# The second message layer's sums in three passes, the degrees of the first graph from lane additions, and the next convolution begun with twelve tiles

## What was changed

The sum for m = 1 is made in three passes, of 4, 2 and 1 blocks. The projections of blocks that are already out, and their norms, are put between the source tiles of the later passes. The combining, the layer norm and the activations go in three parts (14, 6 and 5 tiles), and the last two parts are handled inside the first pass of the convolution `in`, whose products and sums begin when the first twelve tiles are transposed. Degrees come from two places: for source tiles 0 to 9 from 250 small products on TensorE in the first layer (130 at its 15th tile, 120 at its end), for the 15 others from 14 additions of whole rows on VectorE (9 in one stretch, 5 in another) and 25 small products. Two of the three passes are evicted by ScalarE, the load of x is issued behind the degrees, and some buffers move.

```diff
-        EARLY = 4
-        LN_PARTS = ((0, 12), (12, TILES))
-        LN_LATE = 10
+        AGG_PASSES = ((0, 4), (4, 6), (6, BLOCKS))
+        LN_PARTS = ((0, 14), (14, 20), (20, TILES))
+        PROJECT_BANKS = (0, 1, 2, 3, 0, 1, 2, 3, 4, 5, 0, 1, 2)
+        PROJECT_FREED = (0, 0, 0, 0, 2, 4, 6, 8, 0, 0, 10, 12, 14)
+        PROJECT_AT = ({4: (0,), 6: (1,), 9: (2,), 11: (3,), 14: (4,), 16: (5,), 18: (6,)}, {9: (7,), 12: (8,), 15: (9,)})
+        NORMS_AT = (8, 18)
+        ROWS_FIRST = (2, 3, 1)
+        DEGREES_AT, TURN_DEGREES_AT = 22, 2
+        TURNED_FIRST = 3
+        TURN_BANKS_2 = (4, 5, 3, 7, 4, 5, 6)
+        TURNED_BEFORE = (1, 2, 3, 4, 5, 6, 7)
+        TURN_LAST_AT = {3: 10, 4: 10, 5: 15, 6: 15}
+        PRODUCTS_AT = {11: 3, 14: 4, 18: 5, 20: 6}
+        LANES_FIRST = 10
+        ROWS_EARLY = 9
...
+        COLUMN_TILES = 10
+        EARLY_COLUMNS = 13
+        EARLY_COL = 32
...
+            def sum_lanes(t0, t1):
+
+                lanes = lane_degrees[:, 0:COLS]
+                for t in range(t0, t1):
+                    of = adj[:, COLUMN_TILES * PAD:COLUMN_TILES * PAD + COLS] if t == COLUMN_TILES + 1 else lanes
+                    step(nc.vector.tensor_tensor(lanes, of, adj[:, t * PAD:t * PAD + COLS], ALU.add))
+                if t1 == TILES:
+                    nc.vector.memset(lane_degrees[:, COLS:PAD], 0.0).then_inc(lanes_summed, 1)
+
+            def early_degrees():
+
+                d, kept, deg = dcol[:, 0, 0, :], dcol[:, 0, 1, :], tiny[:, 10, :]
+                dve.wait_ge(deg_ready, 1)
+                step(nc.vector.tensor_copy(deg, psum[:, 7, EARLY_COL:EARLY_COL + TILES]))
+                step(nc.vector.tensor_tensor(deg, deg, psum[:, 7, 0:TILES], ALU.add))
+                step(nc.vector.tensor_scalar(deg, deg, 1.0 / COUNT, 1.0, ALU.mult, ALU.max))
+                rsqrt(d, deg, tiny[:, 11, :])
+                nc.vector.tensor_tensor(d, d, kept, ALU.mult).then_inc(dk_ready, 1)
+                blocks_of(1, 0, 4, first_agg(agg1t[:, 0, :]))
+                sum_lanes(COLUMN_TILES + LANES_FIRST, TILES)
+                blocks_of(1, 4, BLOCKS, first_agg(agg1t[:, 0, :]))
+                early_degrees()
+
+                def take_blocks():
+
+                    dve.wait_ge(agg_half, 4 + 1)
+                    for b in range(*AGG_PASSES[0]):
+                        first_agg(agg1t[:, 1, :])(b).then_inc(blocks_out, 1)
...
+                def agg_factors(n):
+
+                    t0, t1 = LN_PARTS[n]
+                    inv, other, total, half = (tiny[:, k, t0:t1] for k in (5, 6, 7, 11))
+                    dve.wait_ge(norm_ready, 3 + n)
+                    step(v.tensor_copy(total, psum[:, NORMS_BANK[n], NORMS_COL + t0:NORMS_COL + t1]))
+                    step(v.tensor_scalar(other, total, 1e-30, None, ALU.max))
+                    rsqrt(inv, other, half)
+                    step(v.tensor_scalar(inv, inv, 1e12, None, ALU.min))
+                    step(v.tensor_scalar(inv, inv, scales[:, 1:2], None, ALU.mult))
+                    step(v.tensor_tensor(inv, inv, norm1[:, t0:t1], ALU.mult))
+
+                def combine(g):
+
+                    t0, n = GROUPS2[g]
+                    dve.wait_ge(rows_taken, g + 1)
+                    for t in range(t0, t0 + n):
+                        v.scalar_tensor_tensor(tiles(out1)[:, t, :], project_slot(g, 0, n)[:, t - t0, :], tiny[:, 5, t:t + 1],
+                                               own_ring[:, g % OWN_RING, t - t0, :], ALU.mult, ALU.add).then_inc(proj_done, 1)
+
+                def combine_part(n):
+
+                    t0, t1 = LN_PARTS[n]
+                    g0, g1 = t0 // 2, -(-t1 // 2)
+                    for g in range(g0, g0 + ROWS_FIRST[n]):
+                        take_rows(g)
+                    agg_factors(n)
                     for g in range(g0, g1):
-                        if EARLY <= g + 1 < len(GROUPS2):
+                        if g0 + ROWS_FIRST[n] <= g + 1 < g1:
                             take_rows(g + 1)
-                        t0, n = GROUPS2[g]
-                        dve.wait_ge(rows_taken, g + 1)
-                        for t in range(t0, t0 + n):
-                            v.scalar_tensor_tensor(tiles(out1)[:, t, :], project_slot(g, 0, n)[:, t - t0, :], factor[:, t:t + 1], own_rows[:, t, :],
-                                                   ALU.mult, ALU.add).then_inc(proj_done, 1)
+                        combine(g)
...
+                take_blocks()
+                add_squares(0)
+                dve.wait_ge(dk_turned, 1)
+                v.tensor_copy(dk_rows_early, psum[0:2 * TILES, 7, P:2 * P]).then_inc(dkrows_ready, 1)
+                combine_part(0)
                 dve.wait_ge(x_again, 2 * DMA)
                 add_x(0)
-                combine(LN_PARTS[1][0] // 2, LN_LATE)
+                add_squares(1)
                 scale_rows(0)
-                combine(LN_LATE, len(GROUPS2))
-                add_x(1)
-                scale_rows(1)
+                combine_part(1)
+                add_squares(2)
+                combine_part(2)
+                return add_x, scale_rows
...
                     norm1 = first_layer()
+                    packed_masks()
+                    sum_lanes(COLUMN_TILES + 1, COLUMN_TILES + LANES_FIRST)
...
+                        if i == 0 and t == 8:
+                            add_x(1)
+                        if i == 0 and t == 12:
+                            scale_rows(1)
+                            add_x(2)
+                        if i == 0 and t == 16:
+                            scale_rows(2)
...
+                def take_blocks(n):
+
+                    act.wait_ge(agg_half, 4 + n + 1)
+                    for b in range(*AGG_PASSES[n]):
+                        act.wait_ge(squares_added, b - 2)
+                        nc.scalar.activation(new_squares[:, b % 3, :], psum[:, b, 0:BLOCK], ACT.Square, scale=1.0 / (UNIT_SCALE * COUNT)).then_inc(sq_ready, 1)
+                        nc.scalar.activation(agg1t[:, 1, b * BLOCK:(b + 1) * BLOCK], psum[:, b, 0:BLOCK], ACT.Copy,
+                                             scale=1.0 / (UNIT_SCALE * COUNT)).then_inc(blocks_out, 1)
...
+                block_squares()
                 unit_squares(0)
+                take_blocks(1)
                 center_squares(0)
+                second_rows(0, 0, ROWS_EARLY)
+                take_blocks(2)
+                second_rows(0, ROWS_EARLY, LN_PARTS[0][1])
                 unit_squares(1)
-                second_rows(0)
-                center_squares(1)
-                second_rows(1)
-                for g, (t0, n) in enumerate(GROUPS4):
-                    act.wait_ge(h2_turned, g + 1)
-                    nc.scalar.activation(nodes_t[:, t0 * P:(t0 + n) * P], psum[:, g % 4, 0:n * P], ACT.Copy).then_inc(h2t_ready, 1)
+                for g in range(TURNED_FIRST):
+                    keep_turned(g)
...
+                        if i == 0 and t == 8:
+                            unit_squares(2)
+                        if i == 0 and t == 12:
+                            center_squares(1)
+                            second_rows(1, *LN_PARTS[1])
+                            keep_turned(3)
+                            center_squares(2)
+                        if i == 0 and t % 4 == 0 and t >= 16:
+                            keep_turned(t // 4)
+                        if i == 0 and t == 16:
+                            second_rows(2, *LN_PARTS[2])
...
-                    for d in range(TILES):
-                        for t in range(TILES):
-                            last = pe.matmul(psum[:, 7, d:d + 1], adj[:, t * PAD + d * P:t * PAD + (d + 1) * P], kept16[:, t:t + 1],
-                                             start=(t == 0), stop=(t == TILES - 1))
-                    last.then_inc(deg_ready, 1)
...
+                def part_norms(n):
+
+                    t0, t1 = LN_PARTS[n]
+                    pe.wait_ge(squares_added, AGG_PASSES[n][1])
+                    pe.wait_ge(dkrows_ready, 1)
+                    for t in range(t0, t1):
+                        last = pe.matmul(psum[:, NORMS_BANK[n], NORMS_COL + t:NORMS_COL + t + 1], agg_squares[:, t * P:(t + 1) * P], ones[:, 0:1],
+                                         start=True, stop=True)
+                    last.then_inc(norm_ready, 1)
+
+                def sum_degrees():
+
+                    pe.wait_ge(lanes_summed, 1)
+                    for t in range(TILES):
+                        last = pe.matmul(psum[:, 7, t:t + 1], lane_degrees[:, t * P:(t + 1) * P], ones_col[:], start=True, stop=True)
+                    last.then_inc(deg_ready, 1)
+
+                for n, (b0, b1) in enumerate(AGG_PASSES):
+                    pe.wait_ge(blocks_out, BLOCKS + (4 if n == 0 else BLOCKS))
+                    for t in range(TILES):
+                        if n == 0 and t == DEGREES_AT:
+                            sum_degrees()
```

(152 more changed lines are left out.)

41 lines of the change are left out of this document (18 added, 23 removed).

## The program it belongs to

```python
def _priv_conv(h, src, dst, n, Wl, bl, Wr, scale):          # L0, used twice, 128 -> 256 -> 128
    xn = _l2norm(h)
    agg = segment_sum(xn[src], dst, num_segments=n)
    h_norm = norm(h, axis=-1, keepdims=True)
    out = _l2norm(agg) * h_norm * scale
    out = out @ Wl + bl + h @ Wr
    return _l2norm(out)

def gcn_conv(x, W, b, src, dst, mask, n):                   # L1: in, down, bottom, up, out
    h = x @ W
    deg = 1.0 + segment_sum(mask, dst, num_segments=n)
    dinv = rsqrt(deg)
    norm = dinv[src] * dinv[dst] * mask
    agg = segment_sum(h[src] * norm[:, None], dst, num_segments=n)
    return agg + h * (1.0 / deg)[:, None] + b

h = maximum(_layernorm(x), 0);  x = x + L0(h, edges)
h = maximum(_layernorm(x), 0);  x = x + L1(h, edges)
```

## The kernel as it stood

| what | before |
|---|---|
| median of 3 runs | 1123.99 us (1118.6 to 1125.58) |
| the profiled execution: its own time, its span | 1122.16 us, 1120.4 us |
| mean granted TensorE clock | 0.922 |
| TensorE busy | 934.1 us (83%), 7347 products |
| VectorE busy | 572.7 us (51%) |
| ScalarE busy | 395.5 us (35%) |
| chain that ended last, by engine | PE 54%; DVE 33%; ACT 5%; DMA 4% |
| VectorE comparison of 128x3072 bf16 (L1024), one | 1783 ns |

### One profiled run, no edit

One profiled execution on the slowest core, in us unless ns is written; L12 is line 12 of the kernel. 1 busy time (PEld: TensorE's weight loads), 2 busy tenths in 40 slices (PEclk: granted clock), 3 DMA queues, 4 the chain that ended last, 5 costly groups with the idle time before them and its releaser, 6 DMA issues.

```text
span 1120.4 us, 17869 instructions
## 1 busy us (share of the span) xinstructions
PE 934.1 (83%) x7347; PEld 606.6 (54%) x7347; DVE 572.7 (51%) x1630; ACT 395.5 (35%) x869; POOL 69.5 (6%) x91
## 2 busy tenths in 40 slices
PE   0446999998799999979999988888976785678997
PEld 0335767766455556966455555566534443444654
DVE  4799999986931011652120257456452653445222
ACT  1538999982561000372010031445204401220300
POOL 2100000000000000000000000522005200020000
PEclk9769999999899999859999999998998696889999
DMA  6430000007900000011000001774014200140002
GB/s 188 141 84 1 1 2 1 2 1 301 406 27 1 1 1 1 1 62 59 1 1 1 1 1 44 259 208 163 1 33 132 65 1 1 30 176 31 31 1 59
DMA packets 42595, 70.63 MB, mean 63 GB/s; under 512 B 3631, under 2 KB 30530, under 8 KB 41993
## 3 DMA queue, kind: packets, MB, share of 16 engines
q1 hardware_dynamic: 34418, 48.41, 12.7%
q0 software_dynamic: 4176, 17.86, 5.0%
q10 hardware_dynamic: 3910, 3.12, 1.1%
HBM read 33.08 MB, written 41.09 MB: 66 GB/s over the span
## 4 chain that ended last, share of the span: by engine, by line
PE 54%; DVE 33%; ACT 5%; DMA 4%; issue 3%; POOL 1%; ACTq 0%; DVEq 0%; POOLq 0%; SPq 0%
PE psum L2821 24%; PE psum L2281 12%; DVE region L1031 7%; DVE region L1024 6%; PE psum L2589 4%; PE psum L2186 2%; PE psum L2783 2%; DVE region L1538 2%; DMA half_table<-region 2%; POOL region L786 1%; DMA nodebuf<-in_x 1%; PE psum L2365 1%; PE psum L2803 1%; PE psum L2211 1%; DVE region L1272 1%
## 5 line engine op out<-in xcount | busy, mean ns | idle before, releaser
L2821 PE MATMUL psum<-adj,region 128*128 128x448 fp8e4 x1050 | 201.7, 352 | 0.0
L2821 PEld LDWEIGHTS psum<-adj,region 128*128 128x128 f16 x1050 | 102.6, 98 | 92.7
L2281 PE MATMUL psum<-adj,region 128*128 128x448 fp8e4 x700 | 135.7, 355 | 3.1 <-DVE region L1265 3.1
L2211 PE MATMUL psum<-region 128*128 128x200 bf16 (+2 forms) x1176 | 110.0, 228 | 21.5 <-DVE region L1031 21.3
L2211 PEld LDWEIGHTS psum<-region 128*128 128x128 bf16 x1176 | 92.6, 99 | 55.7 <-DVE region L1031 31.3
L2281 PEld LDWEIGHTS psum<-adj,region 128*128 128x128 f16 x700 | 68.9, 98 | 66.9 <-issue 5.5
L2821 PE MATMUL psum<-region 128*128 128x448 fp8e4 (+2 forms) x426 | 82.2, 354 | 13.9 <-DVE region L1731 13.9
L1883 ACT ACTIVATE adj<-psum 128x400 fp8e4<-128x400 f32 x196 | 86.6, 518 | 19.4 <-PE psum L2215 18.9
L1031 DVE TENSOR_TENSOR region<-iota_key,region 128x1200 bf16<-128x1200 bf16 x147 | 93.1, 711 | 0.0
L2186 PE MATMUL psum<-adj,region 128*128 128x448 fp8e4 x350 | 92.1, 356 | 0.0
L1024 DVE TENSOR_TENSOR region<-iota_lo,region 128x3072 bf16<-128x3072 bf16 x49 | 87.4, 1783 | 0.3 <-PE psum L2215 0.2
(11 more groups left out here) (352 smaller groups left out, 1214.8 us busy)
## 6 DMA issues: line engine op xcount, KB each, us to landing
both_table<-adj SPq DMA_DIRECT2D x1, 10000.0 KB, 28.1
adj_table<-adj SPq DMA_DIRECT2D x1, 10000.0 KB, 53.5
edge_table<-edges SPq DMA_DIRECT2D x1, 4656.0 KB
region<-dk_dram SPq DMA_DIRECT2D x2, 1568.0 KB, 8.7
adj_table<-region SPq DMA_DIRECT2D x1, 2704.0 KB, 8.9
half_table<-region SPq DMA_DIRECT2D x2, 832.0 KB, 7.0
both_table<-region SPq DMA_DIRECT2D x1, 1650.0 KB, 8.7
xs_dram<-nodebuf SPq DMA_DIRECT2D x1, 1600.0 KB, 5.5
```

The costliest lines, as they stand in the source:

```text
L2211: pe.matmul(psum[:, q % BUILD_BANKS, i * KEYS + k0:i * KEYS + k1], hot_lo[:, r, c, j, :, i], hot_key[:, r, c, j, k0:k1, i], start=(n == 0) ...
L2281: last = pe.matmul(psum[:, b, 0:BLOCK], weight(t, k), adj[:, t * PAD + b * BLOCK:t * PAD + (b + 1) * BLOCK], start=(t == 0 and k == 0), st ...
L2821: last = pe.matmul(psum[:, b, 0:width], here[:, t, k, :], rows, start=(t == 0 and k == 0), stop=(t == n_src - 1 and k == 1))
```

## On the chip

The edit saved 2.6% of the run time.

The changed kernel took 1092.6 us (median of 10 runs, 1089.12 to 1095.59), the kernel before 1122.11 us (10 runs beside them): a ratio of 0.9744, 95% interval 0.9722 to 0.9766, or 29.5 us less. I had forecast 1102 us and 1093 to 1111, counted from the 1123.99 us that the kernel before had taken until then. The profiled executions differ by 1120.4 - 1089.2 = 31.2 us of span.

The account below looks back on a forecast made before the run. The prediction took TensorE to bound the kernel between the second message layer's last sum and the convolution's first. Its terms, 16.7 - 1.5 + 8 + 7 - 4.5 - 4 = about 22 us less, gave 1102 us, range 1093 to 1111.

Parts of the forecast that it names:

- Three things leave that path: On TensorE between message layer and convolution: degree products (16.7 us) and idle (about 8) go, remaining work speeds up (about 7).
- I put about 1.5 us for what is left: In the first layer, the 250 small products replacing the 625 degree products still cost TensorE about 1.5 us.
- The idle of about 8 us goes too: Between the second message layer's last sum and the convolution's first, TensorE's idle time of about 8 us disappears.
- a wait for norms, factors and combining, about 4.5 us: After the last pass of the m = 1 sum, a new wait adds about 4.5 us.
- stalls of about 4 us inside the convolution's first pass: There, ScalarE's squares of the last part stand before tiles TensorE wants, adding about 4 us.
- The remaining work runs nearer full clock between sums: Projections, norms, transposes and weight products on TensorE, placed between sums, get about 7 us shorter.
- The 14 row additions need 2 to 3.5 us each: On VectorE, the row additions for the degrees take 28 to 49 us in all.
- evictions would hardly be late: On VectorE, 28 to 49 us of additions, against 29 us idle in 303 to 347 alone, should hardly delay evictions.

Follow-up runs that it names:

- 625 in a block: The changed kernel with all 625 degree products on TensorE before source tile 22, without row additions or early products: 1108.25 us, ratio 0.9904.

## Afterwards

### Why the prediction had the direction right and the gain too small

**The main cause.** Between the message layer's sums and the convolution's, the kernel before ran a serial chain over VectorE and ScalarE (463.9 to 501.5 us) that no large sum covered. The change lays that chain under sums: its first part under the second and third pass of the m = 1 sum, the rest under the convolution's first pass, which starts with twelve tiles. With that, TensorE has 1.07 us of idle time left before the convolution, where it had 8.0, and its own work becomes the path; so it counts that 0.6 us of degree products stand where 16.5 us stood. Starting the convolution only when all tiles are ready, everything else as in the changed kernel, took 1112.66 us, a ratio to the kernel before of 0.9931 against 0.9744: the early start carries 21 of the 29 us, given the rest of the change.

**"Three things leave that path", first the degree products, 16.7 us.** This step failed in its reasoning, and with it the first sentence of the prediction, that TensorE bounds the kernel there; its number came out by luck. The products were not on the path: TensorE was busy with them while the chain of waits ran over VectorE and ScalarE. With the new way to the degrees alone in the kernel before, the time was 1120.47 us against 1120.41 (ratio 1.0003, 0.998 to 1.0025), and TensorE waited 9.96 and 10.36 us for ScalarE instead. With everything else of the change and the 625 products kept on TensorE between the sums, the time was 1105.94 us (ratio 0.9873), 14.5 us over the changed kernel by the ratios. The degree products are worth about 0 before the pipelining and 14.5 us after it. The sum was right because both were made together. I read "TensorE is busy" as "TensorE bounds"; the chain of waits of the kernel before holds no product of TensorE from 463.9 to 501.5 us.

**"I put about 1.5 us for what is left" of the degrees.** 0.6 us for the 25 products, 0.1 for the transpose. The 250 early ones cost nothing: 130 ran from 281.4 us in a hole of 3.27 us that TensorE had while it waited for VectorE, 120 from 299.5 us in one of 3.06 us, and the first sum started at 302.75 us, 302.90 before.

**"The idle of about 8 us goes too", and "a wait for norms, factors and combining, about 4.5 us".** The 8.0 us went. The new wait was mis-sized: 1.07 us, for ScalarE's squares and copy of the last block of sums. Norms, factors and combining of the last five tiles are hidden behind three groups of projections, the transposes of tiles that are ready, and the weight products. I had counted their latency and set too little of that work against it.

**And "stalls of about 4 us inside the convolution's first pass".** There were almost none: in 476.3 to 523 us TensorE was busy for 45.4 of 46.7 us, and 1.19 of the rest is a wait at its end, for VectorE's work on the finished pass, which the kernel before has too. ScalarE did have the squares of the last part in front of the tiles that TensorE wanted, as I said, but they ended in time. These two mis-sized terms, 3.4 and 4 us, make up nearly all of what the forecast of 22 us lacks against the 29.5 us measured (31.1 in the profiled executions). With the degree products left aside, the other terms of the forecast come to 8 + 7 - 4.5 - 4 = 6.5 us; the run that keeps the 625 products on TensorE gained 14.2 us (ratio 0.9873).

**"The remaining work runs nearer full clock between sums", about 7 us.** Right, and somewhat small: projections, norms, transposes and the pass's weight products came from 46.3 to 37.5 us (24.5 + 8.3 + 5.9 + 7.6 against 23.5 + 5.4 + 2.8 + 5.8), 8.8 us for the same products; the sums around them were 0.75 us longer. The granted clock was 0.64 in the stretch with the norms and 0.50 in the one with the transposes before. After, it was 0.97 over 414 to 465 us, which hold the projections and most norms, and 1.00 from there on; one fall is left, to 0.81 in 427 to 432 us behind the 28 norms, where 16 projections took 2.73 us from start to start instead of 1.78.

**"The 14 row additions need 2 to 3.5 us each".** They took 3.42 us each, and the claim that evictions would hardly be late came true by a narrow margin. VectorE in the changed kernel (L1191 are the additions, L1092 the evictions of the first four blocks of m = 0):

```profile
339.93 3.42 DVE L1191 TENSOR_TENSOR nodebuf<-adj 128x3136 f16<-128x3136 fp8e4 x1
343.38 27.64 DVE L1191 TENSOR_TENSOR nodebuf<-nodebuf,adj 128x3136 f16<-128x3136 f16 x8
...
371.40 2.22 DVE L1092 TENSOR_SCALAR region<-psum 128x448 f32<-128x448 f32 x4
373.54 3.42 DVE L1191 TENSOR_TENSOR nodebuf<-nodebuf,adj 128x3136 f16<-128x3136 f16 x1
```

The evictions end at 373.6 us and TensorE needs the banks at 374.27 us. The other five additions, 17 us, stand behind them; in front of them they would, as an estimate from these rows (371.1 + 17.1 + 2.2 = 390.4 against 374.3 us), have made TensorE wait some 16 us; that was not tried. The Trainium skill, page "VectorE: DVE Perf Modes", section "What auto-detection actually checks", has the faster mode of a two-source operation only where every tensor is 16-bit. The rows agree: with an fp8 operand an element took 3.42 us / 3136 = 1.09 ns, against 1.783 us / 3072 = 0.58 ns for the all-bf16 comparison of this kernel.

### What to carry to other kernels

Before a long group of small instructions is priced, see whether the chain of waits goes through it: beside a chain of other engines it is worth nothing (here 0 of 16.5 us), and it gets nearly its full price back (14.5 us of the 15.9 that were taken out) as soon as that chain is covered. So cover the chain first, and then count each product. A serial chain of normalisations is covered by splitting it unevenly, a large part first, and letting the consumer's long sums start on what is ready (21 us here). When a filler is put into an engine's idle time, cut it where the next eviction is due: 9 additions fitted with 0.7 us to spare.

### What the runs showed of the hardware

The one-column degree products (fp8 weights, 16-bit column) cost the same at either level of the clock: 130 with a granted clock of 1.00 took 3.43 us from start to start (26.4 ns each), 625 in the kernel before (0.62 in 473.7 to 490.3 us) took 16.53 us (26.4 ns), and 625 in a block at 0.77 and 0.50 took 16.8 us without the 0.44 us of idle time (26.9 ns). In 478 to 486 us of the kernel before, where the granted clock was 0.50 throughout, the profile has 307 of them in 8.0 us. The Trainium skill, page "TensorE: Matmul & The Clock Gate", section "Wait — 56ns, not 53.3ns?", gives about 25 ns as the least from start to start however few the columns; the trace agrees within 2 ns, and adds that the lower level doesn't change it for these products. It does for others: the norms are one-column products too, but in f32, and took 109 ns each at 1.00 (28 in 3.05 us of the changed kernel) and 166 ns at 0.64 (50 in 8.30 us of the kernel before); why they follow the clock and the others don't was not tried. The wide work behind a block of degree products is dearer as well: 32 sums took 8.02 us instead of 6.05.

I had not expected that the clock falls while TensorE is busy: in the block of 625 products it was busy for 9.16 of 9.60 us and the granted clock was 0.50, without a wait of note before it. The one-column norms did the same, 0.64 in 448.0 to 456.2 us of the kernel before, with TensorE busy throughout.
